# A graph network on one core: tile visits of the adjacency counted singly, and the sort dealt anew

### Which function is being tuned?

```python
h = relu(layernorm(x)); x = x + L0(h, beta, src, dst)          # attention over the edges
h = relu(layernorm(x)); x = x + L1(h, edge_attr_3, ...)        # spherical convolution
h = relu(layernorm(x)); x = x + L2(h, src, dst)                # ten steps of propagation
h = relu(layernorm(x)); x = x + L3(h, edge_index, edge_attr_32, ...)  # edge network

# L0
e = beta[0] * sum(norm_h[src] * norm_h[dst], axis=-1)
p = softmax of e over the edges of each dst
out = segment_sum(feat[src] * p[:, None], dst)
# L2, ten times
f = 0.9 * segment_sum((f * src_norm)[src], dst) * dst_norm + 0.1 * feat0
```

### What was edited?

A window's first eight tiles are visited in straight code, with the masks in four buffers used in turn; the remaining tiles, one at least, are visited one by one in a loop, with a fifth buffer of their own and a semaphore of its own. The table of first tiles and counts is made for units of one tile with at least nine, so no tiles are added behind the last. The sort's 196 groups are dealt 96, 52 and 48 to adjacency, attention and propagation, where it was 104, 44 and 48.

```diff
-SORT_A, SORT_B = 104, 148
+SORT_A, SORT_B = 96, 148
-WU = 5
-TW = -(-T // WU) * WU
+WA = 8
+KSLOTS = 4
...
-                    ... (wlo[:, :], whi[:, :], WHI, NW, WU, 2, TW)):
+                    ... (wlo[:, :], whi[:, :], WHI, NW, 1, WA + 1, T)):
...
-        hot_low = sb("hot_low", [P, WU, P], BF16)
-        hot_key = sb("hot_key", [P, WU, KEYS], BF16)
+        hot_low = sb("hot_low", [P, KSLOTS + 1, P], BF16)
+        hot_key = sb("hot_key", [P, KSLOTS + 1, KEYS], BF16)
...
+            more = eng.snap(lo + WA, min_val=WA, max_val=T - 1)
+            hi = eng.snap(lo + (both >> 10))
...
-                    lo, hi = bounds(dve, w2 * 2 + i)
-                    with dve.Fori(lo, hi, WU) as t:
-                        for j in range(WU):
-                            take(dve, s_hot_free)
-                            v.tensor_scalar(hot_low[:, j, :], m.cols[:, 0:P], m.low[:, bass.ds(t + j, 1)], None,
-                                            ALU.is_equal)
-                            v.tensor_scalar(hot_key[:, j, :], m.cols[:, :], m.key[:, bass.ds(t + j, 1)],
-                                            m.first[:, bass.ds(w2 * 2 + i, 1)],
-                                            ALU.subtract, ALU.is_equal).then_inc(s_hot, 1)
+                    w = w2 * 2 + i
+                    lo, more, hi = bounds(dve, w)
+                    for j in range(WA):
+                        take(dve, s_hot_free)
+                        v.tensor_scalar(hot_low[:, j % KSLOTS, :], m.cols[:, 0:P], m.low[:, bass.ds(lo + j, 1)], None,
+                                        ALU.is_equal)
+                        keys(w, j % KSLOTS, lo + j)
+                    with dve.Fori(more, hi, 1) as t:
+                        take(dve, s_more_free)
+                        v.tensor_scalar(hot_low[:, KSLOTS, :], m.cols[:, 0:P], m.low[:, bass.ds(t, 1)], None, ALU.is_equal)
+                        keys(w, KSLOTS, t)
...
+            pe.sem_inc(s_hot_free, KSLOTS)
+            pe.sem_inc(s_more_free, 1)
...
-                    for j in range(WU):
-                        tile(i, j, j == 0)
-                    with pe.Fori(lo + WU, hi, WU):
-                        for j in range(WU):
-                            tile(i, j, False)
+                    for j in range(WA):
+                        tile(i, j % KSLOTS, j % KSLOTS, j == 0, s_hot_free)
+                    with pe.Fori(more, hi, 1):
+                        tile(i, KSLOTS, KSLOTS, False, s_more_free)
                     pe.drain().then_inc(s_full[i], 1)
```

More of the change, by code:

```diff
@@ L324, in _ @@
             run(v.tensor_copy(m.low[:, 0:T], low16[:, :]))
-            v.memset(m.key[:, T:TW], -1.0)
-            v.memset(m.low[:, T:TW], 0.0)
             x, y, z = vec[:, 0, :], vec[:, 1, :], vec[:, 2, :]
@@ L431, in _ @@
             for first_, last_, to, n, unit, least, tiles in (
-                    (rngm[:, 0, :], rngm[:, 1, :], CHI, NC16, UN, 1, T), (wlo[:, :], whi[:, :], WHI, NW, WU, 2, TW)):
+                    (rngm[:, 0, :], rngm[:, 1, :], CHI, NC16, UN, 1, T), (wlo[:, :], whi[:, :], WHI, NW, 1, WA + 1, T)):
                 s_, i_ = span[:, 0:n], spani[:, 0:n]
@@ L499, in sem @@
             return ctx.enter_context(nc.semaphore(f"adja_{name}"))
-        hot_low = sb("hot_low", [P, WU, P], BF16)
-        hot_key = sb("hot_key", [P, WU, KEYS], BF16)
+        hot_low = sb("hot_low", [P, KSLOTS + 1, P], BF16)
+        hot_key = sb("hot_key", [P, KSLOTS + 1, KEYS], BF16)
         ps = [ctx.enter_context(nc.psum_tensor(f"adja_ps{i}", [P, KEYS], F32)) for i in range(2)]
         sort = Sort(ctx, nc, m, a, "adja", 0, SORT_A)
-        s_hot, s_hot_free = sem("s_hot"), sem("s_hot_free")
+        s_hot, s_hot_free, s_more_free = sem("s_hot"), sem("s_hot_free"), sem("s_more_free")
         s_full = [sem(f"s_full{i}") for i in range(2)]
@@ L511, in bounds @@
         def bounds(eng, w):
[L513 to L516, removed]
+            both = eng.value_load(m.tab[0:1, bass.ds(w + WHI, 1)], min_val=1024 * (WA + 1), max_val=1024 * (T + 1) - 1)
+            lo = eng.snap(both & 1023, min_val=0, max_val=T - WA - 1)
+            more = eng.snap(lo + WA, min_val=WA, max_val=T - 1)
+            hi = eng.snap(lo + (both >> 10))
+            return lo.with_bounds(min_val=0, max_val=T - WA - 1), more, hi.with_bounds(min_val=WA + 1, max_val=T)
         block = ctx.enter_context(nc.Block())
@@ L522, in _, with keys, tile @@
             v = nc.vector
+            def keys(w, slot, t):
+                v.tensor_scalar(hot_key[:, slot, :], m.cols[:, :], m.key[:, bass.ds(t, 1)], m.first[:, bass.ds(w, 1)],
+                                ALU.subtract, ALU.is_equal).then_inc(s_hot, 1)
             with dve.Fori(0, NW // 2) as w2:
                 for i in range(2):
-                    lo, hi = bounds(dve, w2 * 2 + i)
-                    with dve.Fori(lo, hi, WU) as t:
-                        for j in range(WU):
-                            take(dve, s_hot_free)
-                            v.tensor_scalar(hot_low[:, j, :], m.cols[:, 0:P], m.low[:, bass.ds(t + j, 1)], None,
-                                            ALU.is_equal)
-                            v.tensor_scalar(hot_key[:, j, :], m.cols[:, :], m.key[:, bass.ds(t + j, 1)],
-                                            m.first[:, bass.ds(w2 * 2 + i, 1)],
-                                            ALU.subtract, ALU.is_equal).then_inc(s_hot, 1)
+                    w = w2 * 2 + i
[9 more added lines that the diff above has]
+                        keys(w, KSLOTS, t)
         @block.tensor
         def _(pe):
-            def tile(i, j, first):
+            def tile(i, low, slot, first, s_free):
                 take(pe, s_hot)
@@ L540, in tile @@
                     n = min(BANK, KEYS - c)
-                    last = nc.tensor.matmul(ps[i][:, c:c + n], hot_low[:, j, :], hot_key[:, j, c:c + n],
+                    last = nc.tensor.matmul(ps[i][:, c:c + n], hot_low[:, low, :], hot_key[:, slot, c:c + n],
                                             start=first, stop=True, skip_group_check=True)
-                last.then_inc(s_hot_free, 1)
-            pe.sem_inc(s_hot_free, WU)
+                last.then_inc(s_free, 1)
+            pe.sem_inc(s_hot_free, KSLOTS)
+            pe.sem_inc(s_more_free, 1)
             with pe.Fori(0, NW // 2) as w2:
                 for i in range(2):
-                    lo, hi = bounds(pe, w2 * 2 + i)
+                    lo, more, hi = bounds(pe, w2 * 2 + i)
                     take(pe, s_read[i])
-                    for j in range(WU):
-                        tile(i, j, j == 0)
-                    with pe.Fori(lo + WU, hi, WU):
-                        for j in range(WU):
-                            tile(i, j, False)
+                    for j in range(WA):
+                        tile(i, j % KSLOTS, j % KSLOTS, j == 0, s_hot_free)
+                    with pe.Fori(more, hi, 1):
+                        tile(i, KSLOTS, KSLOTS, False, s_more_free)
                     pe.drain().then_inc(s_full[i], 1)
@@ L1597, in program @@
             m.room = sb("room", [P, NP], F32, adj)
-            m.key, m.low = m.room[:, 0:TW], m.room[:, TW:2 * TW]
-            m.first = m.room[:, 2 * TW + KEYS // 2:2 * TW + KEYS // 2 + NW]
-            m.cols = m.room[:, 2 * TW:2 * TW + KEYS // 2].bitcast(I16)
+            m.key, m.low = m.room[:, 0:T], m.room[:, T:2 * T]
+            m.first = m.room[:, 2 * T + KEYS // 2:2 * T + KEYS // 2 + NW]
+            m.cols = m.room[:, 2 * T:2 * T + KEYS // 2].bitcast(I16)
             m.pos = sb("pos", [P, T], I32, adj)
```

### Where does the old version spend its time?

The page is one execution under the profiler, slowest core; times in us unless marked ns, Lnnn a source line. Parts: engine busy times, 40 slices in busy tenths (PEclk is TensorE's granted clock), DMA queues, the critical chain, the costliest instruction groups (busy, mean ns, idle before and its releaser), DMA issues. The chain is left out here.

```text
span 4111.3 us, 66536 instructions
## 1 busy us (share of the span) xinstructions
PE 2698.4 (66%) x14225; PEld 1637.4 (40%) x14276; DVE 1932.7 (47%) x4646; ACT 814.2 (20%) x2248; POOL 2345.7 (57%) x2609
## 2 busy tenths in 40 slices
PE   0057777768886466666666666999856666666667
PEld 0012222235554233333333333666545454454544
DVE  7889999955555444444444443222222222222221
ACT  2001111136654111111111111000012121222221
POOL 0046777666600777777777403762067777777770
PEclk9589999977777555555555556999855555555555
DMA  8011111101000222222222210100022222222221
GB/s 321 0 29 23 23 23 23 23 21 24 23 1 7 55 55 54 57 58 54 55 56 58 47 28 21 24 23 8 0 41 40 40 41 40 40 40 40 40 40 10
DMA packets 310321, 165.23 MB, mean 40 GB/s; under 512 B 198686, under 2 KB 291150, under 8 KB 310062
## 3 DMA queue, kind: packets, MB, share of 16 engines
q1 hardware_dynamic: 176462, 77.09, 7.3%
q0 software_dynamic: 76224, 53.32, 6.4%
q10 hardware_dynamic: 57600, 34.43, 3.3%
HBM read 105.11 MB, written 58.29 MB: 40 GB/s over the span
## 5 line engine op out<-in xcount | busy, mean ns | idle before, releaser
L1330 POOL DMA_INDIRECT edge_half<-half_rows,edge_idx x814 | 769.8, 946 | 255.2 <-issue 236.0
L910 POOL DMA_INDIRECT conv_ring<-features,hw x784 | 742.1, 947 | 249.6 <-issue 245.3
L541 PE MATMUL adja_ps<-adja_hot_key,adja_hot_low 128*128 128x512 bf16 (+1 forms) x1950 | 444.0, 347 | 294.1 <-PEq L77 252.9
L1416 PE MATMUL edge_ps_s<-edge_hid,edge_hot 128*128 128x64 f32 x1628 | 391.8, 420 | 276.5 <-PEq L77 276.5
L487 POOL DMA_INDIRECT sorted_edges<-adja_pay,adja_place x416 | 419.9, 1009 | 185.4 <-issue 99.4
L1416 PEld LDWEIGHTS edge_ps_s<-edge_hid,edge_hot 128*128 128x128 f32 x1628 | 372.3, 329 | 370.5 <-issue 361.6
L531 DVE TENSOR_SCALAR adja_hot_key<-room 128x800 bf16<-128x800 int16 x1000 | 491.7, 492 | 0.0
L541 PEld LDWEIGHTS adja_ps<-adja_hot_key,adja_hot_low 128*128 128x128 bf16 x2000 | 162.7, 100 | 575.1 <-issue 523.6
L1145 PE MATMUL prop_ps<-adjT,wide 128*96 128x512 bf16 (+1 forms) x1750 | 352.1, 358 | 38.3 <-PEq L77 38.3
L1371 DVE TENSOR_TENSOR edge_pre<-edge_ps_h,edge_half 128x256 f32<-128x256 f32 (+1 forms) x222 | 89.1, 401 | 605.0 <-DMA edge_half<-half_rows,edge_idx 504.1
L927 DVE TENSOR_TENSOR room<-conv_hot,room 128x1792 f32<-128x1792 f32 x100 | 202.5, 2025 | 209.6 <-DVEq L77 209.3
(11 more groups left out here) (292 smaller groups left out, 3680.2 us busy)
## 6 DMA issues: line engine op xcount, KB each, us to landing
sorted_edges<-setu_blank SPq DMA_DIRECT2D x44, 527.0 KB, 11.1
edge_half<-half_rows,edge_idx POOLq DMA_INDIRECT x814, 2.4
conv_ring<-features,hw POOLq DMA_INDIRECT x784
source_rows<-conv_ring SPq DMA_DIRECT2D x112, 112.0 KB
room<-source_rows ACTq DMA_DIRECT2D x100, 112.0 KB
wide<-source_rows ACTq DMA_DIRECT2D x100, 112.0 KB
edge_pay<-sorted_edges SPq DMA_DIRECT2D x150, 68.0 KB, 2.0
adja_pay<-pay_in SPq DMA_DIRECT2D x104, 68.0 KB
```

The source lines that it names most:

```text
L541: last = nc.tensor.matmul(ps[i][:, c:c + n], hot_low[:, j, :], hot_key[:, j, c:c + n], start=first, stop=True, skip_group_check=True)
L910: pool.indirect_dma_start(ring[:, q, j, :], None, a.h, bass.IndirectOffsetOnAxis(src[:, g * UN + j:g * UN + j + 1], 0)).then_inc(s_row[q], 16)
L1330: pool.indirect_dma_start(half[:, j, :], None, a.half, bass.IndirectOffsetOnAxis(idx[:, j:j + 1], 0)).then_inc(s_half[q], 16)
L1416: last = nc.tensor.matmul(ps_s[:, :], hot[:, j, :], hid[:, j, :], start=first and j == 0, stop=True, skip_group_check=True)
```

### How long did it take before?

| | |
|---|---|
| time, median of 3 runs | 4054.96 us (4054.06 to 4095.12) |
| the profiled execution's own time | 4113.28 us |
| its span | 4111.3 us |
| PE (TensorE matmul) busy | 2698.4 us, 66% |
| DVE (VectorE) busy | 1932.7 us, 47% |
| POOL (GpSimd) busy | 2345.7 us, 57% |
| ACT (ScalarE) busy | 814.2 us, 20% |
| masks of 128 x 800, L531 | x1000, 491.7 us busy, mean 492 ns |
| masks of 128 x 128, L529 | x1000, 269.7 us busy, mean 270 ns |
| matmuls of the adjacency, L541 | x1950, 444.0 us busy, mean 347 ns |
| scatters of the sort in adjacency, L487 | x416, 419.9 us busy, mean 1009 ns |

### What was expected?

The prediction took GpSimd's sort scatters to set the adjacency stage's end, with VectorE's masks close behind. Eight sort groups less remove 48 us: 4055 - 48 = 4007 us, range 3990 to 4032.

### Did it help?

Run time went down by 1.3%.

| | before | after |
|---|---|---|
| median of 13 runs each | 4093.6 us | 4079.84 us |
| lowest to highest | 4054.06 to 4102.12 | 4011.75 to 4090.39 |
| mean of the 13 | 4083.6 us | 4061.6 us |
| profiled execution: own time, span | 4113.28, 4111.3 us | 4078.05, 4076.1 us |

The reported ratio is 0.9865 (95% interval 0.9818 to 0.9912). It must be read with care, since the runs of both kernels fall into a low group of five and a high group of eight (before 4054 to 4070 and 4094 to 4102 us, after 4012 to 4038 and 4078 to 4090), and the ratio sets the low group of after against all 13 of before; like with like, the medians differ by 30.8 us (low) and 14.1 us (high). Over all runs the medians differ by 13.8 us (0.3%), the means by 22.0 us (0.5%).

The account below looks back on a forecast made before the run.

Parts of the forecast that it names:

- VectorE's mask chain: Adjacency stage: 1000 mask visits in 623.5 us become some 910, near 570 us with the loop's joints.
- The second term: Starting time of the sum: the kernel before the change taken at 4055 us, from which 48 us were subtracted.
- That GpSimd sets the stage's end and so the sort's share the sum: Adjacency: GpSimd's scatters end last; eight groups less remove 48 us, last scatter near 818, attention begins near 825.
- the moved groups: Attention: GpSimd is nearly idle in the last 196 us, with 3.26 us of work, so 48 us more fit.
- That the masks end near 800: Adjacency: VectorE's masks end near 800, ahead of GpSimd even if each window costs 0.2 us more.
- The rival named there: Adjacency: single-slot loop makes windows 6.6 us instead of 6.2; masks end near 890, time 4075 us; chance of slower 0.06.
- The direction, faster: Whole kernel: 1.2% less time; chance of faster by over 1% 0.66, within 1% 0.28, slower 0.06.

### Why was the prediction wrong?

The forecast was 4055 - 48 = 4007 us; the median came out at 4079.84, 72.8 us above. Two terms failed, by about the same amount.

The main cause of the small gain: VectorE's mask chain was forecast to fall from 623.5 us to about 570, since a window of 32 nodes needs nine visits instead of ten, and it took 616.3 (229.4 to 845.7), so the masks and not the sort ended the stage. The count was right (909 visits; 910 forecast), the price of what lies between visits was not. VectorE's busy time in the stage fell by 40.1 us, and its idle time before the first masks rose by 32.8, from 39.4 to 72.2. Of the five buffers the eight straight visits now share a ring of four, and the loop has the fifth alone. At a window's head VectorE now needs the first buffer again at its fifth visit, when TensorE has only just begun the window (2.03 us after VectorE did, in one window read from the trace). What it loses there it also lacks at the window's end, at the joint between the last visit and the next window's first, where its sequencer has to leave the loop and read the next bounds. With the five buffers joined to one ring and everything else left as changed, the same 909 visits ended at 822.0 and 823.8 instead of 845.7 in two traces, and the idle time was 47.1 us in the second. TensorE's clock does not explain this: in windows where it was granted in full, nine visits took 5.61 and 5.64 us instead of 5.82. That shows the ring's part in the traces; in time it is not shown, as the four timed runs of that kernel (4045.96 to 4063.26 us) lie within the spread of the 13 as changed.

The loop's single buffer cost some more: in the nine windows with ten visits the tenth cost 1.97 us at full clock instead of 0.57, some 13 us together. The ring's 22 to 24 and these 13 are most of the 45 us that were lost of the 52 which 91 visits at 0.57 us make; the rest, some 9 us, was not traced to one place, and a longer joint it is not, since with the ring of five the joint was 0.86 and 0.85 us beside 0.91 before the change. Taking the loop out but keeping the ring of four moved the wait instead of removing it (fifth visit 1.01 us after the fourth instead of 0.68; joint 0.71 instead of 1.06); with the nine tenth visits left out, the masks ended at 820.1. With the ring of five in place, taking the loop and the tenth visits out as well brought the end of the masks to 779.4, another 43 to 44 us earlier, of which the tenth visits make 18, and the median to 4014.37 us; so what each of the two is worth depends on whether the other is still there.

That VectorE's sequencer works ahead of the engine and loses this lead in a wait is inferred from where the idle time stands; the sequencer's own steps were not tested one by one. The Trainium skill, "TensorE: Matmul & The Clock Gate", in the section on the array's architectural detail, gives VectorE's queue eight entries in strict order; no run here measures that depth.

The second term is the base. 4055 us was the median of three runs, one of which had 4095; over 13 runs the median of the same kernel is 4093.6. That alone is 38.6 of the 72.8 us, and the 34.2 left are the 48 forecast less the 13.8 by which the medians differ. A range of 42 us around a kernel whose three times already spread over 41 was too narrow.

Point by point. That GpSimd sets the stage's end and so the sort's share the sum: GpSimd's part itself was right (last scatter forecast near 818, measured 815.0; the moved groups fitted into attention, though of the 196 us that the forecast called nearly idle some 27 lie behind attention's last tile, which ends at 1308.8 before the change, and the 3.26 us of work belong to the next stage), but the masks, not the sort, ended the stage, at 847.7 instead of 825. The new deal alone, with the old visits, gave a ratio of 0.9993 (0.9958 to 1.0027). That the masks end near 800, "ahead of GpSimd even if each window costs 0.2 us more", is the step that failed: mean windows took 6.16 us where 5.7 was the forecast, 0.46 more. The rival named there, that the loop with its single buffer costs more at each window than the saved visit, had the right place; its size, 6.6 us, was too large, and its single buffer made some 13 us beside the 22 to 24 of the ring of four, which was not thought of. The time that the rival gave, 4075 us, lies near the median by luck: it had the kernel 20 us slower than before, from a base 38.6 us too low. The direction, faster, was right.

In the two profiled executions the gain is 35.2 us of span: 25.9 by attention's start, and 7.8 more between attention's first and last tile (407.6 to 399.8 us), where the change adds only the eight groups of the sort. There the clock granted to TensorE was 0.79 before and 0.81 after.

### What carries over to other kernels?

A ring of buffers between two engines must cover the consumer's latest start, not the mean pace: count how many pieces the producer makes until the consumer frees the first one, and do not pay for a new side path with buffers of that ring. Before taking the saved pieces times their price, look at what the idle time between them hides, and take one part out at a time: here two waits stood behind each other, and taking the loop out alone gained 0.03 us a window, and 0.25 once the ring had five buffers. Take the base of a forecast from the spread of the runs, not from a median of three.

### What did the runs show of the hardware?

In the traces the spread of one and the same code went with TensorE's clock. Attention, the same code in all kernels but for the number of sort groups beside it, took 408 us from its first to its last tile at a granted clock of 0.79, 400 at 0.81, 386 at 0.84 and 355 at 0.92; the untouched masks of the old code ended at 853.3 at 0.95 and at 870.0 at 0.93.

```profile
817.00:1172.00 355.00, 302.45 (x2706) 196.12 (x2707) 225.29 (x614) 241.29 (x402) 210.37 (x260) 0.92 0.09 21
```

This is attention's stretch of the kernel without loop and with the ring of five. The records hold two levels, full and half clock, and nothing between; the means come from how the stretches are mixed. The Trainium skill, "TensorE: Matmul & The Clock Gate", in its Part 1, names these two levels as 2.4 and 1.2 GHz; the records here give only shares of full speed, and agree in that one level is half the other. With fewer columns multiplied per visit the whole adjacency stage ran at half clock (0.50) in the one execution there is, and VectorE's masks ended no earlier (849.1 beside 845.7). How far the clock also sets the spread of the timed runs stays open. A run's mean clock over the whole execution does not tell its time: as changed, the run at 4038.06 us had 0.659, and eight at 4078 to 4090 us had 0.661 to 0.664.
